# Transposed rows stored once in float32, halved in the output pass, whose first batch stays in SBUF

## What was changed

The recurrence pass copies each transposed quarter out of PSUM once into a float32 tile, makes both halves from that tile, and stores the tile alone; the next transpose waits for this copy and no longer for the low half. The halves live in tiles that the output pass keeps using, and the last batch entry is not stored. The output pass is unrolled over the eight entries: it begins with the last entry, whose halves are in SBUF, loads the float32 rows of the others into a ring of three, and makes their halves on ScalarE and VectorE two entries ahead. The last entry of the order is finished and stored by tiles of 128 rows.

```diff
@@ -1901,7 +1901,7 @@
             clock(dve, group, ahead, late)
 
 
-def recurrence_pass(nc, x3_s, gates, wo, uo, bo, in_c, xt_s, WO, YC):
+def recurrence_pass(nc, x3_s, gates, wo, uo, bo, in_c, xt_s, WO, YC, XT):
 
 
 
@@ -1917,7 +1917,7 @@
         BO = ps.sb("bo", [P, D])
         X = ps.sb("x", [P, T, D])
         XN = ps.sb("xn", [P, T, D])
-        XT = [ps.sb(f"xt{h}", [P, C, S], F32R) for h in "hl"]
+        XW = ps.sb("xw", [P, C, S])
         C2 = ps.sb("c2", [P, C, S])
         CH = [ps.sb(f"c{h}", [P, C, S], F32R) for h in "hl"]
         GA = ps.sb("ga", [P, 5, S])
@@ -1932,8 +1932,8 @@
         ln = LayerNorm(ps, X, XN)
         s_wl = [ps.sem(f"wl{i}") for i in range(4)]
         s_whi, s_wlo = ps.sem("whi"), ps.sem("wlo")
-        s_x, s_store, s_dve, s_pj, s_hi, s_lo = (
-            ps.sem(n) for n in ("x", "store", "dve", "pj", "hi", "lo"))
+        s_x, s_store, s_dve, s_pj, s_xw, s_hi, s_lo = (
+            ps.sem(n) for n in ("x", "store", "dve", "pj", "xw", "hi", "lo"))
         s_g, s_gt, s_fc, s_ig, s_c2, s_chi, s_clo = (ps.sem(n) for n in ("g", "gt", "fc", "ig", "c2", "chi", "clo"))
         s_yc, s_ycd = ps.sem("yc"), ps.sem("ycd")
         s_cc, s_u0, s_u0row, s_u0col, s_b0 = (ps.sem(n) for n in ("cc", "u0", "u0row", "u0col", "b0"))
@@ -1979,10 +1979,9 @@
                 load(sp, i)
 
             def store(b):
-                sp.wait_ge(s_lo, b * C + C)
-                for h in range(2):
-                    sp.dma_start(xt_s[h][bass.ds(b, 1), :, :].rearrange("o p n -> (o p) n"),
-                                 f32(XT[h][:]).rearrange("p c n -> p (c n)")).then_inc(s_store, 16)
+                sp.wait_ge(s_xw, b * C + C)
+                sp.dma_start(xt_s[bass.ds(b, 1), :, :].rearrange("o p n -> (o p) n"),
+                             XW[:].rearrange("p c n -> p (c n)")).then_inc(s_store, 16)
 
             with sp.Fori(0, B - 1) as b:
                 sp.wait_ge(s_dve, (b + 1) * ln.DVE_N)
@@ -1992,8 +1991,7 @@
             load(sp, NG)
             sp.wait_ge(s_pj, B * C)
             load(sp, NG + 1)
-            store(B - 1)
-            sp.wait_ge(s_store, 1 + B * 32)
+            sp.wait_ge(s_store, 1 + B * 16 - 16)
 
         @block.gpsimd
         def _(pool):
@@ -2013,7 +2011,7 @@
                 if c == 0 and isinstance(a, int) and a == 1:
                     pe.wait_ge(s_b0, 1)
                 if c >= 2 or not isinstance(a, int) or a:
-                    pe.wait_ge(s_lo, a * C + c - 1)
+                    pe.wait_ge(s_xw, a * C + c - 1)
                 for t in range(T):
                     last = pe.transpose(pj_ps[c % 2][:, t * P:t * P + P], XN[:, t, c * P:c * P + P], ident[:])
                 last.then_inc(s_pj, 1)
@@ -2101,10 +2099,13 @@
 
             def rows_high(a):
                 if not isinstance(a, int) or a:
-                    act.wait_ge(s_store, 1 + a * 32)
+                    act.wait_ge(s_store, 1 + a * 16)
+                    act.wait_ge(s_lo, a * C)
                 for c in range(C):
                     act.wait_ge(s_pj, a * C + c + 1)
-                    act.activation(XT[0][:, c, :], pj_ps[c % 2][:], ACT.Copy).then_inc(s_hi, 1)
+                    act.activation(XW[:, c, :], pj_ps[c % 2][:], ACT.Copy).then_inc(s_xw, 1)
+                    act.wait_ge(s_xw, a * C + c + 1)
+                    act.activation(XT[0][:, c, :], XW[:, c, :], ACT.Copy).then_inc(s_hi, 1)
 
             high_half(act, 0)
             high_half(act, 1)
@@ -2158,7 +2159,7 @@
             def rows_low(a):
                 for c in range(C):
                     dve.wait_ge(s_hi, a * C + c + 1)
-                    dve.tensor_tensor(XT[1][:, c, :], pj_ps[c % 2][:], f32(XT[0][:, c, :]),
+                    dve.tensor_tensor(XT[1][:, c, :], XW[:, c, :], f32(XT[0][:, c, :]),
                                       ALU.subtract).then_inc(s_lo, 1)
 
             low_half(dve, 0)
@@ -2216,83 +2217,127 @@
             dve.wait_ge(s_ycd, T)
 
 
-def output_pass(nc, x3_s, xt_s, g, WO, YC, out):
-
-    RING = 4
+def output_pass(nc, x3_s, xt_s, g, WO, YC, XT7, out):
+
+
+    RING = 3
+    ORDER = [B - 1] + list(range(B - 1))
     with Pass(nc, "out") as ps:
         TG = ps.sb("tg", [P, 2])
         X = [ps.sb(f"x{i}", [P, T, D]) for i in range(RING)]
-        XT = [[ps.sb(f"xt{h}{i}", [P, C, S], F32R) for h in "hl"] for i in range(RING)]
-        Z = [ps.sb(f"z{i}", [P, T, D]) for i in range(RING)]
+        XW = [ps.sb(f"xw{i}", [P, C, S]) for i in range(RING)]
+        XT = [[ps.sb(f"xt{h}{i}", [P, C, S], F32R) for h in "hl"] for i in range(2)]
+        Z = [ps.sb(f"z{i}", [P, T, D]) for i in range(2)]
         z_ps = [ps.ps(f"zp{i}", [P, T, 512]) for i in range(2)]
         s_tg, s_tanh = ps.sem("tg"), ps.sem("tanh_g")
-        s_load = [ps.sem(f"load{i}") for i in range(RING)]
+        s_xw = [ps.sem(f"xw{i}") for i in range(RING)]
         s_rows = [ps.sem(f"rows{i}") for i in range(RING)]
         s_store = [ps.sem(f"store{i}") for i in range(RING)]
-        s_z, s_add, s_th, s_out = ps.sem("z"), ps.sem("add"), ps.sem("th"), ps.sem("out")
-        TURNS = B // RING
-        ADDED = 2
-
-        def rows(a, i, r):
-            return a[bass.ds(i * RING + r, 1), :, :].rearrange("o (t p) d -> p (o t) d", p=P)
+        s_hi, s_lo, s_z, s_add, s_th, s_out = (ps.sem(n) for n in ("hi", "lo", "z", "add", "th", "out"))
+
+        def rows(a, n):
+            return a[ORDER[n]:ORDER[n] + 1, :, :].rearrange("o (t p) d -> p (o t) d", p=P)
+
+        def halves(n):
+            return XT[n % 2] if n else XT7
 
         block = ps.block()
 
         @block.sync
         def _(sp):
-            with sp.Fori(0, TURNS) as i:
-                for r in range(RING):
-                    sp.wait_ge(s_z, i * RING + r + 1)
-                    for h in range(2):
-                        sp.dma_start(f32(XT[r][h][:]).rearrange("p c n -> p (c n)"),
-                                     xt_s[h][bass.ds(i * RING + r, 1), :, :].rearrange("o p n -> (o p) n")
-                                     ).then_inc(s_load[r], 16)
-                    sp.wait_ge(s_store[r], 1 + i * 16)
-                    sp.dma_start(X[r][:], rows(x3_s, i, r)).then_inc(s_rows[r], 16)
+            for n in range(B):
+                r = n % RING
+                if n:
+                    if n > RING:
+                        sp.wait_ge(s_lo, n - RING)
+                    sp.dma_start(XW[r][:].rearrange("p c n -> p (c n)"),
+                                 xt_s[ORDER[n]:ORDER[n] + 1, :, :].rearrange("o p n -> (o p) n")
+                                 ).then_inc(s_xw[r], 16)
+                if n >= RING:
+                    sp.wait_ge(s_store[r], n // RING * 16)
+                sp.dma_start(X[r][:], rows(x3_s, n)).then_inc(s_rows[r], 16)
 
         @block.tensor
         def _(pe):
-            pe.sem_inc(s_z, RING)
-            with pe.Fori(0, TURNS) as i:
-                for r in range(RING):
-                    pe.wait_ge(s_load[r], i * 32 + 32)
-                    pe.wait_ge(s_add, i * RING + r - 1 + ADDED)
-                    for t in range(T):
-                        last = split3(nc, z_ps[r % 2][:, t, :], lambda h, k: XT[r][h][:, k, t * P:t * P + P],
-                                      lambda h, k: WO[h][:, k, :], range(C))
-                    last.then_inc(s_z, 1)
+            for n in range(B):
+                if n:
+                    pe.wait_ge(s_lo, n)
+                if n >= 2:
+                    pe.wait_ge(s_add, n - 1)
+                for t in range(T):
+                    split3(nc, z_ps[n % 2][:, t, :], lambda h, k: halves(n)[h][:, k, t * P:t * P + P],
+                           lambda h, k: WO[h][:, k, :], range(C)).then_inc(s_z, 1)
 
         @block.scalar
         def _(act):
-            start_at_one(act, *s_store)
             act.dma_start(TG[:], g.partition_broadcast(P)).then_inc(s_tg, 16)
+
+            def high(n):
+                r = n % RING
+                act.wait_ge(s_xw[r], ((n - 1) // RING if r == 0 else n // RING) * 16 + 16)
+                if n >= 3:
+                    act.wait_ge(s_z, (n - 1) * T)
+                act.activation(XT[n % 2][0][:], XW[r][:], ACT.Copy).then_inc(s_hi, 1)
+
+            def store(n):
+                act.wait_ge(s_out, n + 1)
+                act.dma_start(rows(out, n), X[n % RING][:]).then_inc(s_store[n % RING], 16)
+
+            high(1)
             act.wait_ge(s_tg, 16)
             act.activation(TG[:], TG[:], ACT.Tanh).then_inc(s_tanh, 1)
-            with act.Fori(0, TURNS) as i:
-                for r in range(RING + 1):
-                    if r < RING:
-                        act.wait_ge(s_add, i * RING + r + 1 + ADDED)
-                        act.activation(Z[r][:], Z[r][:], ACT.Tanh).then_inc(s_th, 1)
-                    if r:
-                        act.wait_ge(s_out, i * RING + r)
-                        act.dma_start(rows(out, i, r - 1), X[r - 1][:]).then_inc(s_store[r - 1], 16)
+            for n in range(B):
```

(65 more changed lines are left out.)

## The program it belongs to

```python
def _L1_ffn_ref(x, wf, uf, bf, wi, ui, bi, wc, uc, bc, wo, uo, bo, in_c):
    batch = x.shape[1]
    c0 = jnp.broadcast_to(in_c, (batch, in_c.shape[0]))
    def step(c, xt):
        ft = jax.nn.sigmoid(xt @ wf.T + c @ uf.T + bf)
        it = jax.nn.sigmoid(xt @ wi.T + c @ ui.T + bi)
        gt = jnp.tanh(xt @ wc.T + c @ uc.T + bc)
        c = ft * c + it * gt
        return (c, None)
    c_final, _ = lax.scan(step, c0, x)
    h = jnp.tanh(jnp.einsum('tbi,oi->tbo', x, wo) + c_final @ uo.T + bo)
    return h

# in reference():
x = x + jnp.tanh(g_xattn[0]) * _L0_xattn_ref(_layernorm(x, axis=-1), ...)
x = x + jnp.tanh(g_ffn[0]) * _L0_ffn_ref(_layernorm(x, axis=-1), ...)
x = x + jnp.tanh(g_xattn[1]) * _L1_xattn_ref(_layernorm(x, axis=-1), ctx_1024, ...)
x = x + jnp.tanh(g_ffn[1]) * _L1_ffn_ref(_layernorm(x, axis=-1), ...)
```

## The kernel as it stood

| what | value |
|---|---|
| the profiled execution's own time | 2891.78 us |
| its span | 2890.0 us |
| PE busy | 2402.0 us (83%) |
| DVE busy | 1413.3 us (49%) |
| ACT busy | 1021.2 us (35%) |
| from 2780 to 2800 us: PE busy, granted clock, DMA share, rate | 14.37 us, 0.76, 1.00, 392 GB/s |
| from 2800 to 2850 us: the same | 50.00 us, 1.00, 0.92, 343 GB/s |

### Profiler output for the unedited kernel

One profiled execution on the slowest core, in us unless ns is written; L12 is line 12 of the kernel. 1 busy time (PEld: TensorE's weight loads), 2 busy tenths in 40 slices (PEclk: granted clock), 3 DMA queues, 4 the chain that ended last, 5 costly groups with the idle time before them and its releaser, 6 DMA issues. The chain is left out here.

```text
span 2890.0 us, 41493 instructions
## 1 busy us (share of the span) xinstructions
PE 2402.0 (83%) x16555; PEld 1599.0 (55%) x16596; DVE 1413.3 (49%) x1719; ACT 1021.2 (35%) x1209; POOL 599.9 (21%) x204
## 2 busy tenths in 40 slices
PE   6948889898899884258999984898995999999978
PEld 4635555455455452224445432566664788888856
DVE  2135554545544542567767764777864322222224
ACT  2123444444444433035445543444442211111111
POOL 0002554535454554000000000223321000000000
PEclk9968999999999996579999997899997999999989
DMA  2130110110110002311111102122215111111156
GB/s 88 45 115 2 44 40 13 43 38 10 43 39 12 14 10 92 78 47 41 45 47 58 44 16 81 63 76 70 78 51 170 52 44 58 44 44 44 44 214 251
DMA packets 100599, 174.03 MB, mean 60 GB/s; under 512 B 12821, under 2 KB 36373, under 8 KB 95900
## 3 DMA queue, kind: packets, MB, share of 16 engines
q1 hardware_dynamic: 96140, 164.35, 16.7%
q10 hardware_dynamic: 4368, 8.39, 0.8%
HBM read 117.77 MB, written 54.95 MB: 60 GB/s over the span
## 5 line engine op out<-in xcount | busy, mean ns | idle before, releaser
L772 DVE TENSOR_REDUCE att_mx<-att_sn 128x2 f32<-128x1024 f32 x256 | 313.1, 1223 | 199.9 <-PE att_sn L619 198.7
L703 ACT ACTIVATE att_num<-att_st 128x2048 f32<-128x2048 f32 x128 | 240.4, 1878 | 262.5 <-PE att_st L607 155.0
L537 POOL TENSOR_TENSOR att_es<-att_es,att_num 128x2048 f32<-128x2048 f32 x64 | 291.8, 4560 | 11.4 <-ACT att_num L703 5.2
L533 POOL TENSOR_TENSOR att_es<-att_num 128x2048 f32<-128x2048 f32 x32 | 145.7, 4552 | 409.0 <-PE att_pj L589 275.3
L619 PE MATMUL att_sn<-att_kh,att_qh 32*128 32x512 f32 x512 | 125.4, 484 | 68.8 <-DVE att_mx L772 68.8
L2129 ACT ACTIVATE rec_ga<-rec_g,rec_bg 128x512 f32<-128x512 f32 x84 | 57.2, 689 | 312.0 <-PE rec_g L2028 312.0
L619 PEld LDWEIGHTS att_sn<-att_kh,att_qh 32*128 32x128 f32 x512 | 48.5, 186 | 174.3 <-DVE att_mx L772 135.7
L1042 PE MATMUL ffn_h<-ffn_xqt,ffn_w 128*128 128x512 bf16 x486 | 119.3, 389 | 29.4 <-DVE ffn_hs L1372 13.3
L1372 DVE TENSOR_TENSOR ffn_hs<-ffn_h,ffn_fb 128x1024 f32<-128x1024 f32 x64 | 78.1, 1221 | 120.2 <-PE ffn_h L1042 111.2
L1055 PE MATMUL ffn_c<-ffn_hs,ffn_dg 32*32 32x512 f32 x3072 | 119.0, 656 | 10.8 <-issue 4.2
L311 POOL TENSOR_TENSOR ffn_ln_rstd<-ffn_ln_var,ffn_ln_power 128x4 f32<-128x4 f32 x8 | 20.0, 2502 | 509.3 <-DVE ffn_ln_var L332 509.3
(11 more groups left out here) (371 smaller groups left out, 5970.5 us busy)
## 6 DMA issues: line engine op xcount, KB each, us to landing
att_x<-in_x SPq DMA_DIRECT2D x8, 1024.0 KB, 5.5
att_f<-in_fside_BxSxS SPq DMA_DIRECT2D x8, 1024.0 KB, 7.4
heads<-att_o SPq DMA_DIRECT2D x32, 256.0 KB
ffn_ol<-heads SPq DMA_DIRECT2D x8, 1024.0 KB, 5.3
ffn_x<-in_x SPq DMA_DIRECT2D x8, 1024.0 KB, 5.6
x<-ffn_xr SPq DMA_DIRECT2D x32, 256.0 KB, 2.0
xat_x<-x SPq DMA_DIRECT2D x8, 1024.0 KB, 5.2
xat_xr<-x SPq DMA_DIRECT2D x8, 1024.0 KB
```

The lines of the kernel that those rows point to most:

```text
L533: pool.tensor_tensor(ES[:], E[0][:], E[1][:], ALU.add).then_inc(s_sum, 1)
L537: pool.tensor_tensor(ES[:], ES[:], E[k][:], ALU.add).then_inc(s_sum, 1)
L703: act.activation(E[k][:], st_ps[:], ACT.Exp, scale=SCALE).then_inc(s_exp, 1)
L772: dve.tensor_reduce(MX[c % 2][:, m // 2, 2 * DH * (m % 2):2 * DH * (m % 2) + DH + 1:DH], sn_ps[:], AX, ALU.max, negate=True).then_inc(s_ma ...
```

## Measured

The edit cost 0.52% of the run time.

The changed kernel takes 2905.08 us, the median of nine runs (2897.47 to 2912.16). The kernel before, in the runs beside it, takes 2889.99 us. The ratio is 1.0052, with a 95% interval of 1.0037 to 1.0068: slower, where 2877 us and faster was forecast. The profiled execution took 2900.83 us, with a span of 2899.0 us.

The account below looks back on a forecast made before the run. The prediction took TensorE to bound the output pass, its 384 matmuls running back to back for 91.65 us. Gains of 9 + 5.5 + 1.3 = 16 us off 2892.8 gave 2877 us, range 2869 to 2885.

Parts of the forecast that it names:

- the steady state: Output pass: per batch, copy, subtraction, product-sum, addition and tanh in sequence, 10.8 us, just fit within 11.2 us of matmuls.
- The rival named in the prediction: Output pass: 10.8 us chain stretches past 11.2 us by 3 us a batch, plus code fetching, to 2900 us; slower 0.02.
- start and matmuls: Output pass start: first operands already in SBUF, TensorE begins some 9.4 us earlier; counted as 9 us gained.
- tail: Output pass end: 6.6 us of last operations become about 3.5 us in tiles, smaller last store; together about 5.5 us gained.
- recurrence: Recurrence pass, first turn: third and fourth transposes no longer wait for VectorE's low halves; about 1.3 us gained.
- a warm clock at the start of the pass: Output pass start: stall or low clock takes back about 0.3 us of what earlier start and warm clock bring.
- that stall: Output pass, batch 1: needs load, copy and subtraction, can't start before some 2789.9, while batch 0 ends at 2787.5.

## Review

### Why the prediction was wrong

**The main cause.** The change makes the kernel slower because the load of the next transposed rows stands in one in-order queue behind a load of residual rows that waits for a store. With nothing changed but the order of these two loads the kernel took 2877.36 us, against 2905.08 us. The kernel before takes 2889.99 us. It had the same order of loads, but a ring of four buffers where the change leaves three, and its loads went to the matmuls without a copy and a subtraction in between; with four buffers put back the changed kernel took 2873.89 us.

**The step that failed** is the steady state. The prediction let TensorE set the pace, 11.2 us an entry, and asked only whether ScalarE's and VectorE's work for an entry, 10.8 us, fits into it. It never followed what releases the loads. The ring of residual rows, which are overwritten with the output and stored from there, has three buffers. So the load of residual rows three entries on waits for a store, and the queue can't issue what is behind it. The rows of that load behind are copied and subtracted, and VectorE's program has that subtraction ahead of the product-sum whose store the next load waits for. This closes a loop of one entry: 2.35 us product-sum (the tanh times the gate, plus the residual rows), 4.2 store, 0.4 issue, 7.5 landing, 1.95 copy and 2.2 subtraction, 18.6 us in sum and 18.8 us in the first round of the trace.

The Trainium skill says in *DMA: Bandwidth & Descriptors*, section "Anatomy of one DMA — SWDGE (gpsimd) path", that "any semaphore wait happens on the issuing sequencer before dispatch". The trace agrees, with loads issued from the sync engine: the queue was held for 99.8 us by waits for stores, and the load of transposed rows behind, in the four waits that had one, went out 0.4 us after the wait was over.

Breaking, stretching or shortening the loop helps. Issuing the next transposed rows first gives 2877.36 us; four buffers instead of three give 2873.89 us; the product-sum ahead of the subtraction on VectorE gives 2880.85 us, with the stores 12.6 us apart instead of 18.7. The Trainium skill says in *Perfetto Trace Analysis*, section "Optimization Strategy", that the same gap repeating on the engine that should be saturated can mean that there isn't enough SBUF or PSUM for the next tile, and names the buffer count. The trace agrees (four waits of TensorE, 20.1 us, gone with a fourth buffer), but the order of the loads alone, with three buffers, took them away as well.

**What the loop cost.** From the first load of the pass to the end of the last matmul it is 122.7 us with the change and 93.4 us with the order mended, 29.3 us apart. On TensorE these are 20.1 us of waiting, and about 9.2 us of slower matmuls (TensorE busy 100.6 us in one trace, 91.4 us in the other), as the granted clock is 0.82 over each of the three rounds from 2815 to 2872 us, and 1.00 from 2787 us on where the order is mended.

**The rival named in the prediction**, 2900 us, came near the time by luck, as its reason was another: it let the 10.8 us of ScalarE's and VectorE's work grow by 3 us, with slow fetching of the unrolled code. In the changed kernel copy, subtraction, product-sum, addition and tanh still take 10.6 us (2870.89 to 2881.53), and the same code ran at TensorE's pace, 11.24 us an entry, once the two loads were reordered.

**The other terms** came to nearly the forecast sum, though one of them is all but missing. They are seen where the loop is gone (the kernel with the loads reordered):

| term | forecast | measured | how |
|---|---|---|---|
| start and matmuls | 9 us | 7.9 us | first load to last matmul's end, 101.3 to 93.4 us |
| tail | 5.5 us | 6.2 us | last matmul to the end of the span, 12.7 to 6.5 us |
| recurrence | 1.3 us | 0.2 us | from the end of the pass ahead to the first load of the output pass, 581.64 to 581.47 us |
| sum | 16 us | 14.3 us | medians beside each other: 14.0 us |

The first matmul of the pass did come 9.6 us earlier, and the second entry's low half held TensorE for 1.9 us, where 2.4 us were foreseen. The prediction counted on a warm clock at the start of the pass to make up for most of that stall, but the start was slow: some nine matmuls started 0.43 us apart, against 0.23 us behind them, with a granted clock of 0.89 from 2772 to 2787 us. The gain in the recurrence, foreseen because two transposes of the first turn no longer wait for VectorE's low halves, was counted at a place that doesn't set the time. In the changed kernel all low halves of the first entry were ready 1.5 us earlier, counted from the end of the pass ahead, but the third gate's weights weren't. The timeline of the kernel after, at its start:

```profile
2211.32 2.49 DVE L2162 TENSOR_TENSOR columns_now_l<-rec_xw,columns_now_h 128x512 fp32r<-128x512 f32 x4
...
2214.68 1.91 ACT L1955 ACTIVATE rec_wx2h<-rec_ga 128x2048 fp32r<-128x2048 f32 x1 [1.42 <-DMA rec_ga<-in_L_ffn_wc]
```

That copy of weights began 26.05 us after the last product-sum of the pass ahead, and 26.14 us before the change; it now waits 1.42 us for its load. TensorE's waits from 2185 to 2300 us only changed places: those ahead of transposes fell from 4.2 to 0.9 us, others grew, and the sum is 29.5 us after 29.6.

So the change holds gains of some 14 us and a loss of some 28 us, and what was measured is their difference.

### What to carry to other kernels

Before a pace is put down to the busiest engine, follow each buffer round: what frees it, which load waits for that, and what stands behind that load in the same queue. When a ring gets shorter, or when a load that waits for a store is put ahead of one that the engines wait for, add up the whole round (here 18.8 us) and divide it by the entries it spans. In a table of waits the engine named last (here an addition of 2.28 us) can be the end of a chain that starts at a held load.

### What the runs showed of the hardware

- In the changed kernel two gaps of nearly the same length on TensorE had two outcomes. After the one at the output pass's begin (1.9 us), nine matmuls started some 0.43 us apart, the 1.2 GHz level (granted clock 0.89 from 2770 to 2785 us); before the gap, and behind these nine, they were 0.23 us apart. After the one ahead of the second entry (1.8 us) they were at 0.23 us almost at once (granted clock 1.00 from 2785 to 2796 us). After each of the four waits of 4.3 to 5.4 us the restart was slow. The Trainium skill says in *TensorE: Matmul & The Clock Gate*, section "What's actually happening", that the throttled state is the default and activity releases it; the slow restarts agree, and which short gaps bring that state back stays open here.
- With the product-sum put ahead of the subtraction, ScalarE's queue issued a store 0.01 us after the activation ahead of it had begun, and didn't wait out its 1.91 us.
- In the changed kernel two loads of 1 MB issued one after the other, with nothing else queued, landed 7.4 to 7.6 us after the second was issued; a store of 1 MB took 4.2 us until its buffer was free, one of 0.25 MB 2.1 us.
